# Transposes of the next unit's tokens ahead of gate i, right behind the second recurrence step

## What was changed

`tokens(n + 1)` and `gate_x(n, 1)` change places in TensorE's order. Operands, buffers, waits and the orders on the other engines stay.

```diff
                 if u == XL - 1:
                     tokens(0)
                     shift_columns()
+                if has(n, 0, NU - 1):
+                    tokens(n + 1)
                 if x:
                     gate_x(n, 1)
-                if has(n, 0, NU - 1):
-                    tokens(n + 1)
                 if has(n, NB, NU - NB) and n % NB == 0:
                     times_uo(n // NB - 1)
```

## The computation

```python
# x: (8, 1024, 256); sa, ca, ga, sb, cb, gb: rows of a modulation, per batch
h = layernorm(x) * (1 + ca) + sa
def step(h, xb_t):                       # first part: a recurrence over 1024 steps
    h = tanh(h @ A.T + xb_t)
    return h, h @ C.T
x = x + ga * (layernorm(ys + h) * gamma + beta)

h = layernorm(x) * (1 + cb) + sb
def step(c, xt):                         # second part: a cell over the batch axis
    ft = sigmoid(xt @ wf.T + c @ uf.T + bf)
    it = sigmoid(xt @ wi.T + c @ ui.T + bi)
    gt = tanh(xt @ wc.T + c @ uc.T + bc)
    return ft * c + it * gt, None
x = x + gb * tanh(h @ wo.T + c_final @ uo.T + bo)
```

## Where the time went without the edit

| what | value |
|---|---|
| median of 3 runs | 583.91 us (583.27 to 584.09) |
| the profiled execution | 581.56 us, span 579.7 us |
| TensorE busy | 555.0 us (96%), 4632 matmuls |
| VectorE busy | 400.9 us (69%) |
| ScalarE busy | 349.4 us (60%) |
| GpSimd busy | 361.3 us (62%) |
| share of TensorE in the chain that ended last | 72% |

### One profiled run, no edit

One profiled execution on the slowest core, in us unless ns is written; L12 is line 12 of the kernel. 1 busy time (PEld: TensorE's weight loads), 2 busy tenths in 40 slices (PEclk: granted clock), 3 DMA queues, 4 the chain that ended last, 5 costly groups with the idle time before them and its releaser, 6 DMA issues.

```text
span 579.7 us, 13730 instructions
## 1 busy us (share of the span) xinstructions
PE 555.0 (96%) x4632; PEld 537.9 (93%) x4632; DVE 400.9 (69%) x1018; ACT 349.4 (60%) x874; POOL 361.3 (62%) x497
## 2 busy tenths in 40 slices
PE   6999999999988999999999999999999999999992
PEld 3899999989988999999999999999999999998992
DVE  6899999996665666656665666667655576565763
ACT  3766667778347555555665655567555556667550
POOL 4788876675366444444676666667666666677353
PEclk9999999999999999999999999999999999999997
DMA  8555444432434222222214333334332333332254
GB/s 282 157 182 184 127 128 146 131 109 86 135 104 126 65 64 68 80 81 77 82 40 144 92 92 92 94 104 134 116 101 93 92 102 113 97 102 83 63 112 145
DMA packets 58514, 64.10 MB, mean 111 GB/s; under 512 B 5408, under 2 KB 49736, under 8 KB 58448
## 3 DMA queue, kind: packets, MB, share of 16 engines
q1 hardware_dynamic: 58448, 63.26, 36.3%
HBM read 46.44 MB, written 16.81 MB: 109 GB/s over the span
## 4 chain that ended last, share of the span: by engine, by line
PE 72%; DVE 10%; POOL 9%; ACT 4%; issue 3%; DMA 0%; POOLq 0%; DVEq 0%; ACTq 0%; SPq 0%
PE psF L1472 14%; PE psI L1472 13%; PE psG L1472 13%; PE psR L1435 7%; PE psW L1526 7%; POOL hin L656 4%; PE psC L1461 4%; PE psO L1461 3%; DVE hin L1057 3%; PE psT L1507 2%; POOL rstdA L649 2%; DVE pre L1009 1%; ACT hin L815 1%; PE psW L1390 1%; PE psR L1356 1%
## 5 line engine op out<-in xcount | busy, mean ns | idle before, releaser
L665 POOL TENSOR_TENSOR hsl<-hs,hsh 128x512 fp32r<-128x512 f32 x32 | 41.7, 1303 | 78.8 <-DVE state L1200 41.6
L1188 DVE SCALAR_TENSOR_TENSOR lo<-psT,cb1T,hi 128x256 fp32r<-128x256 f32 x60 | 26.3, 480 | 66.7 <-ACT hi L873 66.7
L656 POOL TENSOR_TENSOR hin<-hin,uvec 128x256 f32<-128x256 f32 x64 | 48.6, 780 | 27.6 <-ACT hin L815 27.6
L1435 PE MATMUL psR<-hs,AT 128*128 128x128 f32 x432 | 62.9, 277 | 2.9 <-ACT hs L832 1.8
L1435 PEld LDWEIGHTS psR<-hs,AT 128*128 128x128 f32 x432 | 54.9, 191 | 5.0 <-ACT hs L832 3.1
L928 ACT ACTIVATE psF<-psF,biasT 128x256 f32<-128x256 f32 x64 | 25.9, 444 | 40.4 <-PE psF L1472 40.2
L1097 DVE TENSOR_TENSOR pre<-psR,state 128x256 f32<-128x256 f32 x44 | 18.6, 423 | 44.4 <-PE psR L1435 44.4
L699 POOL TENSOR_TENSOR zn<-zn,tA 128x512 f32<-128x512 f32 x32 | 41.2, 1288 | 12.5 <-ACT zn L846 12.5
L846 ACT ACTIVATE zn<-state,nmA,rstdA 128x256 f32<-128x256 f32 x64 | 35.0, 594 | 20.3 <-POOL nmA L689 20.3
L1057 DVE SCALAR_TENSOR_TENSOR hin<-xin,mvA,uvec 128x256 f32<-128x256 f32 x56 | 43.0, 806 | 2.4 <-DMA h_park<-hin 0.8
L712 POOL TENSOR_TENSOR wx<-wx,uvec 128x512 f32<-128x512 f32 x24 | 31.0, 1293 | 18.1 <-DVE state L1200 18.1
(11 more groups left out here) (356 smaller groups left out, 2371.1 us busy)
## 6 DMA issues: line engine op xcount, KB each, us to landing
h_park<-hin SPq DMA_DIRECT2D x32, 256.0 KB, 2.2
hin<-h_park SPq DMA_DIRECT2D x64, 128.0 KB
xin<-in_L_attn_x_dram SPq DMA_DIRECT2D x64, 128.0 KB
tA<-rows_d SPq DMA_DIRECT2D x32, 256.0 KB, 4.7
out_dram<-state SPq DMA_DIRECT2D x64, 128.0 KB
xin<-in_L_attn_x_dram SPq DMA_DIRECT2D x28, 256.0 KB, 2.9
tW<-rows_d SPq DMA_DIRECT2D x32, 128.0 KB, 4.0
tG<-rows_d SPq DMA_DIRECT2D x24, 128.0 KB, 4.3
```

The source lines that it names most:

```text
L656: pool.tensor_tensor(h, h, sa, ALU.add).then_inc(a_h, 1)
L665: pool.tensor_tensor(pair_of(hsl[:, j], t), pair_of(hs, 2 * p % 4), pair_of(hsh[:, j], t).bitcast(f32), ALU.subtract).then_inc(s_hsl, 1)
L1435: ins = pe.matmul(ps, AT[:, k, m * P:(m + 1) * P], hs[:, k, :, (t - 1) % 4, :], start=(k == 0 and (separate or m == 0)), stop=(k == H - 1 ...
```

## Forecast, written ahead of the run

TensorE was taken to bound the kernel, so only its stream and 2.4 us of waits could matter. Stream nothing, waits 0.4 plus 0.2 to 0.3 us: 583.9 - 0.7 = 583.2 us, range 582.0 to 584.4.

## Measured

New time over old: 0.9973, so close to no change.

The kernel after took 581.42 us (580.59 to 582.32, 10 runs), the kernel before beside it 583.33 us (581.68 to 584.09, 10 runs). The ratio is 0.9973, with a 95% interval from 0.9961 to 0.9984: faster by 0.9 to 2.3 us. The profiled execution of after took 580.59 us with a span of 578.7 us, 1.0 us less than before.

A forecast was written before the change was run, and what follows sets the result against it.

The forecast's parts named there:

- TensorE's own stream: Transposes and gate i's twelve products swap in 31 units; 0.08 us seemed savable, but both orders add to 0.56 us: no gain.
- the longest of the three: Longest of TensorE's three waits from 230 us on: no gain, since ScalarE was busy with the norm.
- the two shorter waits: TensorE's waits for gf: 0.4 us gained where ScalarE idled at 534.82 us, 0.2 to 0.3 us at the shortest wait.
- gate i's hidden starts: In some units the start of gate i, which waits for the cell state, gets hidden behind the transposes; no size given.
- two terms: The gains forecast at two TensorE waits: 0.4 us by ScalarE's idle time at 534.82, 0.2 to 0.3 us at the shortest.
- The feared stall: Last ten units: earlier hi and lo delay the norm, xn comes late, TensorE stalls 0.2 us each: 585.5 us; slower 0.12.

The follow-up runs named there:

- the first comparison: Whole change (transposes ahead of gate i in all units) against the kernel before, 10 runs each: 581.42 us against 583.33, ratio 0.9973.
- the second: Whole change once more, on the chip of the partial changes, against the kernel before: 581.68 us against 583.04, ratio 0.9977.

## Afterwards

### Why the prediction was right in its mechanism and missed the time

**The cause.** The kernel became faster because the transposes in two of the 31 reordered units, 24 and 29, stand sooner. In those two, ScalarE sat idle for them (1.01 and 0.37 us) before it could make `hi`, the high part of the transposed tokens. Behind `hi` follow, one after the other, the low part `lo`, the residual, the statistics and `gf`, the product of forget gate and cell state, all on VectorE. TensorE waited for `gf` at the end of this chain, 0.24 us ahead of unit 25 and 0.69 us ahead of unit 30; with the change it waits 0 and 0.34 us. With these two units alone reordered the kernel took 581.79 us against 583.04, ratio 0.9978 (0.9968 to 0.9989); the whole change, on the same chip, gave 0.9977. With all the others reordered and these two left it took 583.47 against 582.70, 1.0011 (1.0001 to 1.0022).

**That TensorE's own stream gains nothing: right.** The prediction held that it costs nothing for the transposes (fp32) to change their neighbours from fp32r to fp32 products, since the 0.08 us that a change of type seems to cost is given back in the distance to a following fp32 product. With the 22 units that hold recurrence steps reordered, the kernel took 583.00 us against 583.04, ratio 0.9998 (0.9986 to 1.0010). The trace has the recurrence step at 0.89 us ahead of transposes and 0.81 ahead of fp32r products, which pays for the one delay of 0.08 us less.

**That only TensorE's waits for `gf` can give time, and the longest of the three gives none: right.** The longest, 1.43 us ahead of unit 29, is 1.41 after. There `hi` starts behind the norm at once, at 524.86 us before and 524.76 after, and the transposes had been ready.

**The size of the two shorter waits: too small, and this is the step that failed.** 0.4 us had been put on the wait ahead of unit 30, and 0.2 to 0.3 on the one ahead of unit 25. In the trace of the whole change the two units are 0.49 and 0.54 us shorter, with these two alone reordered 0.48 and 0.45. The recorded idle time had been taken as the loss, but records overlap. Ahead of unit 25, a product is recorded with 0.28 us while the next may start 0.12 us after it: the start distance was 489.18 - 488.66 = 0.52 us and is 0.12 after, so 0.24 us of idle time were 0.40 us lost. In unit 29 ScalarE's idle time of 0.37 us, which had been rounded to 0.4, was a delay of 0.48: ScalarE's first instruction on the transposes started 1.47 us behind the start of the norm, and starts 0.99 us behind it after, 0.10 us before the record of the norm ends. What unit 24 shows beyond 0.40 us is pace and not wait: in the kernel with all units but 24 and 29 reordered, unit 24 has the old order and its whole wait of 0.24 us, and yet is 0.15 us shorter than before, since its first three blocks of twelve products ran at the faster of two paces (1.36 to 1.37 us a block in place of 1.41 to 1.42).

**That gate i's hidden starts add a little: there was nothing to hide.** The prediction counted on a start of gate i that waits for another engine. The kernel before has none in units 0 to 30: gate i's first product starts 0.11 to 0.12 us behind the last one of gate g in units 22 to 30, and in the units with a recurrence step 0.80 to 0.81 us behind the start of the step's eight (0.91 in unit 0). The reordered units without a wait of TensorE didn't get shorter. From unit 0 to unit 24 the kernel after falls 0.20 us behind, and from unit 25 to unit 29 another 0.18. With 0.06 us at the start, 1.03 us in two units become 0.59 at unit 30 (1.03 - 0.06 - 0.20 - 0.18), and 0.71 at VectorE's last instruction. This loss isn't a price of the new order that every trace shows: with all units but these two reordered, the trace is 1.16 us behind the kernel before at unit 0 and 1.14 at the end, while the timed runs put it at 0.1 to 1.3 us slower.

**The level and the range.** The forecast gain of 0.7 us was taken off 583.9 us, the median of three runs. Ten runs gave 583.33, and 31 others 583.04, with single ones from 581.73 to 584.59. The range ended at 582.0, and the time was 581.42. The forecast of 583.2 was 1.8 us too high: 0.6 us are this base, 1.2 us the timed gain of 1.9 less the 0.7 forecast. That the trace of the whole change shows 0.71 us, the very sum forecast, is luck: two terms were 0.3 to 0.4 us too small together, and what the other units lost in that execution took about as much away.

**Open.** The traced gain is 0.71 and 0.84 us in two executions, the timed one 1.9 us (0.9 to 2.3) in the first comparison and 1.3 us (0.7 to 1.9) in the second. The second agrees with the traces, the first just doesn't. The two waits mis-sized account for 0.4 us of the 1.2 at most, so most of it stays open. Which part of the difference is chance and which a wait that is longer in the usual execution of the kernel before than in the profiled one (581.56 us, faster than every timed one) wasn't tried. Nor is it shown why the kernel with all but the two units reordered was timed 0.1 to 1.3 us slower. Wherever the rest of the gain lies, it goes with the two units: they alone gave 0.9978.

**The feared stall.** The strongest way to a slower kernel was that ScalarE's and VectorE's norm work would be pushed back in the last ten units, so that the transposes' operand `xn` comes late. It didn't happen. Its price of 585.5 us doesn't add up either: ten stalls of 0.2 us are 2.0 us, 585.9 us on the base of 583.9 and 585.2 us on the forecast of 583.2. One new wait for xn appeared, 0.45 us in unit 0. It cost nothing, as the next gate f waited for `gf` anyway. Kernel after:

```profile
175.02 0.66 PE L1507 MATMUL psT<-ident,xn 128*128 128x128 f32 x4 [0.45 <-ACT xn L846]
181.97 0.36 PE L1472 MATMUL psF<-hi,wfT_hi 128*128 128x256 f32 x1 [1.25 <-DVE gf L1208]
```

The second wait was 1.64 us before. The unit starts 0.05 us later than before, and was 0.06 us later already one unit ahead.

The Trainium skill, in "Perfetto Trace Analysis", section "Optimization Strategy", advises to find the gaps on the most-contended engine, to see whose semaphore ends them, and to make those dependencies start sooner. This case agrees, and shows that the second engine's own gaps are no guide: ScalarE sat idle for the transposes 18.7 us in 23 places before and 0.2 us in one after, and only the two places whose chain ended in a gap of TensorE gave time.

### What to carry to other kernels

When an engine is nearly full, list its waits one by one and follow each back: a producer moved sooner pays only where the consumer's chain ends in one of them, and there the engine in between must have been idle for it. Take a wait's worth from the distance of starts less the usual distance, not from the idle time between records, on every engine of the chain. And reorder only the units that have such a wait, since elsewhere the same move gave nothing here; a gain of a few tenths of a per cent is to be judged from more than three runs of the kernel before.

### What the runs showed of the hardware

- The pace of fp32r products (128x256) isn't constant even where nothing waits: blocks of twelve take 1.36 to 1.37 us or 1.41 to 1.42. In unit 17 the stretch from the step to the gates' products with the cell state shrank from 4.17 to 4.07 us with the new order, and those three blocks then grew from 4.09 to 4.24 us. The granted clock in this part is 1.00 in both kernels. What sets the pace isn't known.
- Four fp32 transposes take 0.36 us of TensorE up to an fp32r product and 0.43 to 0.44 up to an fp32 one. Each is recorded with 0.27 us. The Trainium skill, in "TensorE: Matmul & The Clock Gate", "Part 4: PE-mode transpose", has about 275 ns for a bf16 one within a kernel; the recorded time of these fp32 ones (0.27 us) is as long, but by the distance of starts each took about 0.1 us.
- Executions of one program differ by up to 2.9 us on one chip (the kernel before, 581.73 to 584.59 us in 31 runs). The trace of the kernel with only units 24 and 29 reordered was 1.82 us behind that of the kernel before ahead of the stage that was changed, and stayed within 0.02 us of that up to unit 24.
